# Loading the fields of a logic network in the order of need, into places still empty, with weights earlier in the queue

### Which function is being tuned?

```python
x_not = jnp.take(field_vectors, not_idx, axis=1)                      # not_idx = [2, 3]
t = jnp.tanh(jax.nn.relu(x_not @ Wn1 + bn1) @ Wn2 + bn2)
iv = field_vectors.at[:, not_idx, :].set(t)
def pair_fuse(pairs, W1, b1, W2, b2):
    v = jnp.concatenate([iv[:, pairs[:, 0]], iv[:, pairs[:, 1]]], axis=-1)
    return jax.nn.relu(v @ W1 + b1) @ W2 + b2
and_out = pair_fuse(and_pairs, Wa1, ba1, Wa2, ba2)                    # and_pairs = [[0, 1], [2, 3]]
or_out  = pair_fuse(or_pairs, Wo1, bo1, Wo2, bo2)                     # or_pairs = [[4, 5]]
processed = jnp.zeros((8,)).at[and_pairs.reshape(-1)].set(1.0).at[or_pairs.reshape(-1)].set(1.0)
remaining = 1.0 - processed
sum_res = and_out.sum(axis=1) + or_out.sum(axis=1) + jnp.einsum('bfh,f->bh', iv, remaining)
return sum_res / (and_pairs.shape[0] + or_pairs.shape[0] + remaining.sum())
```

### What was edited?

SyncE's list of loads is put in another order. Before, five halves of other fields stood ahead of the weights of step 4 (second pair) and step 5 of layer 0, and all eight fields were loaded by the end of layer 1. Now one field stands there, one goes with layer 0's last weights and layer 1's first, one with layer 1's later ones, two with layer 2, and two with the OR and output layers. VectorE works out at the start, from all indices, which field is needed when (first the members of the AND pairs, then those of OR, then the rest) and gives each a place; the engines then read the places from a table instead of computing them in registers. Four of the seven fields land in a place of the tiles that is still empty, so that their load need not wait for a landing half. The ring of raw weight pairs in layers 0 and 1 has five members instead of three. The second negated field is no longer loaded a second time and copied to a spare place; the spare field (it counts only if both negated indices are the same) is loaded late and turned into place 1. The turning of fields, the sum over the remaining fields and the first half of the output's finish move to other points of VectorE's program.

```diff
...
-SLOTS = 5
+SLOTS = 7
+SPARE = FIELDS
+NOT_RING = (0, 1, 2, 5, 6)
...
-                fill((layer, step, p), n % 3, 1 if layer else NQ, pair_of(layer, last, p))
+                fill((layer, step, p), NOT_RING[n % len(NOT_RING)], 1 if layer else NQ, pair_of(layer, last, p))
...
+    def __init__(self, eng):
         self.eng = eng
-        raw = [self.register() for _ in range(2)]
-        eng.load(raw, not_idx)
-        self.raw = [eng.snap(r) for r in raw]
-        self.n0 = self.small(self.raw[0] & (FIELDS - 1))
-    def second_index(self):
-        self.n1 = self.small(self.raw[1] & (FIELDS - 1))
-        self.second = self.small(ne(self.n0, self.n1))
-    def field1(self):
-        return self.small(self.n1 * self.second + ne(self.n0, 1) * (1 - self.second))
-    def prepare(self):
-        self.p1 = self.small(self.swap0(self.n1) + 1 - self.second)
-    def spare(self):
-        reg = self.register()
-        self.eng.reg_mov(reg, self.second * FIELDS + 1)
-        return self.eng.snap(reg, min_val=1, max_val=FIELDS + 1)
-    def register(self):
-        Slots.made += 1
-        return self.eng.alloc_register(f"slots_{Slots.made}")
+    def load(self, src, n):
+        regs = []
+        for _ in range(n):
+            Fields.made += 1
+            regs.append(self.eng.alloc_register(f"field_{Fields.made}"))
+        self.eng.load(regs, src)
+        return [self.small(self.eng.snap(r)) for r in regs]
...
-    raws = [wraw[:, 2 * s:2 * s + 2, :] for s in range(3)] + [hid[:, 12:14, :], hid[:, 14:16, :]]
+    scratch = xt[:, 5 * BLK, :]
+    def piece(at, n, rows=None):
+        flat = scratch[:, at:at + n * (rows or 1)]
+        return flat.rearrange("p (a b) -> p a b", b=n) if rows else flat
+    hit = piece(0, FIELDS, FIELDS)
+    grid = piece(64, FIELDS, FIELDS + 1)
+    grid_b = piece(136, FIELDS, FIELDS + 1)
+    key, place, rem, need = (piece(208 + FIELDS * n, FIELDS) for n in range(4))
+    count = piece(240, FIELDS + 1)
+    same = piece(249, 1)
+    last_field = xt[:, (FIELDS - 1) * BLK:FIELDS * BLK, :]
+    raws = ([wraw[:, 2 * s:2 * s + 2, :] for s in range(3)] + [hid[:, 12:14, :], hid[:, 14:16, :]]
+            + [last_field[:, 0:2, :], last_field[:, 2:4, :]])
...
-    half_land = [half_view(land[:, n * HB:(n + 1) * HB, :]) for n in range(2)]
+    def landing(s, half):
+        at = half * HB
+        if s in (2, 3, FIELDS - 1):
+            return half_view(land[:, at:at + HB, :])
+        place_at = (0 if s == SPARE else s + 1) * BLK + at
+        return half_view(xt[:, place_at:place_at + HB, :])
...
-        def field_half(q, field):
-            if q == 0:
+        def field_half(s, half):
+            if s == 2 and half == 0:
                 sp.wait_ge(pairs_done, 1)
-            if q >= 2:
-                sp.wait_ge(transposed, 2 * BLK // 2 + 2 * (q - 2) + 2)
-            load_half(sp, field, q % 2, half_land[q % 2], half_landed[q % 2])
-        slots = Slots(sp, not_idx)
-        load_half(sp, slots.n0, 0, not_land[0], not_landed[0])
+            elif s == 3:
+                sp.wait_ge(transposed, turned(2, half, 1))
+            elif s == FIELDS - 2:
+                sp.wait_ge(w_lo_ready, pair_of(1, 6, 1) + 1)
+            elif s == FIELDS - 1:
+                sp.wait_ge(x_lo_ready, pair_of(2, 6, 2 * half + 1) + 1)
+            elif s == SPARE:
+                sp.wait_ge(x_lo_ready, X_OUT0)
+                sp.wait_ge(rest_step, BLK // 2)
+            load_half(sp, fields[s - 2], half, landing(s, half), half_landed[s, half])
+        registers = Fields(sp)
+        negated = registers.load(not_idx, 2)
+        load_half(sp, negated[0], 0, not_land[0], not_landed[0])
         load_weights(0, 0, 1)
-        slots.second_index()
-        field1 = slots.field1()
-        load_half(sp, field1, 0, not_land[2], not_landed[2])
+        load_half(sp, negated[1], 0, not_land[2], not_landed[2])
         load_weights(0, 1, 0)
-        load_half(sp, field1, 1, not_land[3], not_landed[3])
+        load_half(sp, negated[1], 1, not_land[3], not_landed[3])
         load_weights(0, 1, 1)
-        load_half(sp, slots.n0, 1, not_land[1], not_landed[1])
         load_weights(0, 4, 0)
-        slots.prepare()
-        fields = [slots.field(s) for s in range(2, FIELDS)]
-        def halves(first, last):
-            for q in range(first, last):
-                field_half(q, fields[q // 2])
-        halves(0, 5)
+        load_half(sp, negated[0], 1, not_land[1], not_landed[1])
         load_weights(0, 4, 1)
         load_weights(0, 5, 0)
-        halves(5, 6)
+        sp.wait_ge(order_ready, 3)
+        fields = registers.load(field_at[0:1, 2:SPARE + 1], SPARE - 1)
+        field_half(2, 0)
+        field_half(2, 1)
         load_weights(0, 5, 1)
         load_weights(0, 6, 0)
-        halves(6, 7)
         load_weights(0, 6, 1)
         load_weights(1, 0, 0)
+        field_half(3, 0)
         load_weights(1, 0, 1)
-        halves(7, 8)
         load_weights(1, 1, 0)
+        field_half(3, 1)
         load_weights(1, 1, 1)
         load_weights(1, 4, 0)
-        halves(8, 12)
         load_weights(1, 4, 1)
+        field_half(4, 0)
         load_weights(1, 5, 0)
-        for half in range(2):
-            field_half(12 + half, field1)
+        field_half(4, 1)
         load_weights(1, 5, 1)
         load_weights(1, 6, 0)
         load_weights(1, 6, 1)
-        spare = slots.spare()
-        for half in range(2):
-            sp.wait_ge(transposed, 2 * BLK // 2 + 26 + 2 * half)
-            at = half * HB
-            sp.dma_start(xt[:, bass.ds(spare * BLK + at, HB), :], hid[:, BLK + at:BLK + at + HB, :]
-                         ).then_inc(spare_landed, DMA)
         for step in (0, 1, 4, 5, 6):
             for p in range(PER_STEP[2]):
                 if (step, p) == (0, 3):
-                    sp.wait_ge(spare_landed, 2 * DMA)
+                    sp.wait_ge(sums_ready, sums_before(1, 4, 1) + 1)
+                    sp.wait_ge(x_lo_ready, pair_of(1, 3, 1) + 1)
                 load_weights(2, step, p)
+                if step in (1, 4) and p % 2 == 1:
+                    field_half(5 if step == 1 else 6, p // 2)
...
+            if n < OR0 + 2:
+                field_half(FIELDS - 1, n - OR0)
...
+            if n in (OUT0 + 2, OUT0 + 3):
+                field_half(SPARE, n - OUT0 - 2)
...
+        for n, first in enumerate((8, 7, 6, 3, 5, 4, 2, 1)):
+            nc.gpsimd.memset(need[:, n:n + 1], float(first)).then_inc(constants_ready, 1)
+        for n in range(FIELDS + 1):
+            nc.gpsimd.memset(count[:, n:n + 1], float(n)).then_inc(constants_ready, 1)
...
-        slots = Slots(pool, not_idx)
-        slots.second_index()
-        slots.prepare()
-        pool.wait_ge(rem_ready, 1)
-        for s in range(FIELDS):
-            nc.gpsimd.tensor_copy(coef[:, s:s + 1], rem[:, bass.ds(slots.field(s), 1)]
-                                  ).then_inc(coef_ready, 1)
...
-        slots = Slots(act, not_idx)
-        member = {}
+        for first, src in ((0, not_idx), (2, and_pairs.rearrange("(o a) b -> o (a b)", o=1)), (6, or_pairs)):
+            n = src.shape[1]
+            act.dma_start(idx_i[:, first:first + n], src.to_broadcast([P, n])).then_inc(idx_landed, DMA)
...
-                    if layer == 1 and p == 0 and step == 1:
-                        slots.second_index()
-                    if layer == 1 and p == 0 and step > 0:
-                        find_member(slots, member, step - 1)
+                    if layer == 1 and p == 0 and step == 3:
+                        act.wait_ge(order_ready, 2)
+                        member = Fields(act).load(place_of[0:1, 2:FIELDS], FIELDS - 2)
...
+            s, rest_of = divmod(turns[0], 4)
+            s += 2
+            half, p = divmod(rest_of, 2)
+            turns[0] += 1
             if p == 0:
-                dve.wait_ge(half_landed[q % 2], QUADS * (q // 2 + 1))
-            blk = q % 2 * HB + 2 * p
-            if q < 12:
-                to = xt[:, (2 + q // 2) * BLK + blk:(2 + q // 2) * BLK + blk + 2, :]
-            else:
-                dve.wait_ge(c_ready, (5 if q == 12 else 6) * HB)
-                dve.wait_ge(x_lo_ready, pair_of(1, 4, 1) + 1)
-                to = hid[:, BLK + blk:BLK + blk + 2, :]
-            transpose_pair(half_land[q % 2], 2 * p, to)
+                dve.wait_ge(half_landed[s, half], QUADS)
+                if 5 <= s < FIELDS:
+                    dve.wait_ge(transposed, turned(s - 1, 1, 1))
+                elif s == SPARE:
+                    dve.wait_ge(rest_step, BLK)
+            at = (1 if s == SPARE else s) * BLK + half * HB + 2 * p
+            transpose_pair(landing(s, half), 2 * p, xt[:, at:at + 2, :])
...
+        def order_fields():
             steps = [0]
             def then(ins):
                 steps[0] += 1
-                ins.then_inc(step_sem, 1)
-                dve.wait_ge(step_sem, steps[0])
-            dve.wait_ge(idx_landed, 2 * DMA)
+                ins.then_inc(order_step, 1)
```

(134 more changed lines are left out.)

73 lines of the change are left out of this document (39 added, 34 removed).

### What did one profiled run look like?

The page is one execution under the profiler, slowest core; times in us unless marked ns, Lnnn a source line. Parts: engine busy times, 40 slices in busy tenths (PEclk is TensorE's granted clock), DMA queues, the critical chain, the costliest instruction groups (busy, mean ns, idle before and its releaser), DMA issues.

```text
span 549.6 us, 6214 instructions
## 1 busy us (share of the span) xinstructions
PE 503.7 (92%) x2124; PEld 407.6 (74%) x2124; DVE 355.9 (65%) x357; ACT 222.5 (40%) x265; POOL 105.6 (19%) x132
## 2 busy tenths in 40 slices
PE   6873985999899799999999999999999999999985
PEld 2653764888687677888888888888888888887864
DVE  2644874778688784566557665969787864448433
ACT  3032442564453756254444453542223254434330
POOL 0296411003100001897525200000000000000000
PEclk9786988799999999999999999999999999999988
DMA  8999996779999839987738422233323322332503
GB/s 192 221 188 222 215 217 129 155 185 193 221 210 246 234 108 233 226 129 127 104 86 178 122 78 76 78 115 87 106 93 99 94 99 96 96 106 84 155 1 76
DMA packets 76767, 78.04 MB, mean 142 GB/s; under 512 B 10896, under 2 KB 49856, under 8 KB 76480
## 3 DMA queue, kind: packets, MB, share of 16 engines
q1 hardware_dynamic: 66112, 60.31, 44.8%
q0 software_dynamic: 10304, 16.81, 18.4%
q10 hardware_dynamic: 320, 0.52, 0.3%
HBM read 73.43 MB, written 2.10 MB: 137 GB/s over the span
## 4 chain that ended last, share of the span: by engine, by line
PE 66%; DMA 12%; DVE 6%; SPq 6%; ACT 3%; issue 2%; ACTq 2%; POOL 1%; DVEq 1%
PE acc L860 66%; DMA w_raw<-in_L_rec_Wn 12%; SPq L272 3%; SPq L249 2%; DVE w_lo L668 2%; DVE x_lo L676 2%; POOL w_raw L394 1%; ACTq L152 1%; ACT w_hi L526 1%; DVE w_lo L671 1%; ACT w_hi L528 1%; DMA w_raw<-in_L_rec_Wa 1%; DVE tiles L844 1%; DVE tiles L840 1%; ACT tiles L560 1%
## 5 line engine op out<-in xcount | busy, mean ns | idle before, releaser
L860 PE MATMUL acc<-x_hi,w_hi 128*128 128x512 f32 x704 | 280.6, 401 | 38.6 <-DVE x_lo L676 34.8
L860 PE MATMUL acc<-x_lo,w_hi 128*128 128x512 f32 x704 | 278.5, 396 | 0.0
L860 PE MATMUL acc<-x_hi,w_lo 128*128 128x512 f32 x704 | 277.9, 395 | 0.0
L860 PEld LDWEIGHTS acc<-x_hi,w_hi 128*128 128x128 f32 x704 | 135.6, 193 | 73.6 <-issue 45.3
L860 PEld LDWEIGHTS acc<-x_hi,w_lo 128*128 128x128 f32 x704 | 135.0, 192 | 28.8
L860 PEld LDWEIGHTS acc<-x_lo,w_hi 128*128 128x128 f32 x704 | 135.2, 192 | 28.0
L528 ACT CAST w_hi<-w_raw 128x1024 fp32r<-128x1024 f32 x51 | 53.5, 1049 | 181.9 <-PE acc L860 122.9
L671 DVE TENSOR_TENSOR w_lo<-w_raw,w_hi 128x1024 fp32r<-128x1024 f32 x51 | 62.2, 1220 | 71.9 <-ACT w_hi L528 71.8
L676 DVE TENSOR_TENSOR x_lo<-tiles,x_hi 128x1024 fp32r<-128x1024 f32 x68 | 82.8, 1218 | 0.0
L668 DVE TENSOR_TENSOR w_lo<-w_raw,w_hi 128x512 fp32r<-128x512 f32 x60 | 38.7, 686 | 57.7 <-ACT w_hi L526 57.7
L534 ACT CAST x_hi<-tiles 128x1024 fp32r<-128x1024 f32 (+1 forms) x68 | 71.2, 1047 | 4.3 <-DVE tiles L635 4.3
(11 more groups left out here) (46 smaller groups left out, 157.6 us busy)
## 6 DMA issues: line engine op xcount, KB each, us to landing
landing<-in_r_field_vectors SPq DMA_DIRECT2D x56, 256.0 KB, 6.5
w_raw<-in_L_rec_Wo SPq DMA_DIRECT2D x64, 128.0 KB, 2.7
w_raw<-in_L_rec_Wa SPq DMA_DIRECT2D x60, 128.0 KB, 3.0
w_raw<-in_L_rec_Wa POOLq DMA_DIRECT2D x48, 128.0 KB, 5.4
w_raw<-in_L_rec_Wn SPq DMA_DIRECT2D x10, 512.0 KB, 4.8
w_raw<-in_L_rec_Wn SPq DMA_DIRECT2D x36, 128.0 KB, 5.8
tiles<-in_r_field_vectors SPq DMA_DIRECT2D x16, 256.0 KB, 7.6
w_raw<-in_L_rec_Wn POOLq DMA_DIRECT2D x32, 128.0 KB, 8.2
```

The lines of the kernel that those rows point to most:

```text
L860: return nc.tensor.matmul(banks[:, b, :], w[:, b * P:(b + 1) * P], x_tile, start=start, stop=stop, skip_group_check=True)
```

### How fast was the old version?

| | |
|---|---|
| median of 3 runs | 552.68 us (552.62 to 559.29) |
| the profiled execution: time, span | 551.39 us, 549.6 us |
| TensorE matmuls (PE) | 503.7 us busy, 92% |
| TensorE weight loads (PEld) | 407.6 us, 74% |
| VectorE (DVE) | 355.9 us, 65% |
| ScalarE (ACT) | 222.5 us, 40% |
| GpSimd (POOL) | 105.6 us, 19% |
| DMA | 78.04 MB, mean 142 GB/s |
| mean granted TensorE clock | 0.962 |

### What did the forecast say?

TensorE bounds the kernel once fed; in the first 100 us transfers set the pace. Gains of about 23, 7 and 1 us, less 3 to 4 us for a later start, sum to about 27 us: 525 us, 80% range 511 to 541.

### Faster or slower?

Faster: a run takes 4.5% less time than it did.

The changed kernel takes 529.71 us (median of 4 runs, 527.72 to 531.69) against 553.25 us before: ratio 0.955, 95% interval 0.947 to 0.963. The profiled execution took 528.93 us, its span is 527.1 us, against 549.6 us. The kernel before, measured again beside each group of runs, took 553.3 to 556.4 us there; the ratios are to the one measured beside, and compare runs better than medians do.

What follows compares the result with a forecast made beforehand.

Steps and rivals of the forecast that it cites:

- largest term: First 100 us: new field order and five raw pairs bring weights earlier, about 23 us back of about 47 us lost.
- two small ones: Between 100 and 212 us about 7 us back; at the start 3 to 4 us lost to VectorE's index steps.
- about 23 us back before 100 us: Before 100 us, mainly layer 0: one field ahead of the fifth step's weights and five raw pairs return about 23 us.
- The term of layer 1, "about 7 us": Between 100 and 212 us: fewer field halves and a table instead of ScalarE register arithmetic return about 7 us.
- The ring of five raw pairs: Layer 0: five raw pairs instead of three let the fifth step's weights come early, within the about 23 us.
- The late start, "3 to 4 us": Before the first transposition: some 26 VectorE steps of about 0.25 us, partly hidden behind loads, lose 3 to 4 us.
- The forecast's way to the other side: Accumulating chains hold layer 0, late start paid in full, late field turns stall VectorE's weight splits: ending at 556 us.
- 1 us for the finish: At the output's finish: spreading it returns about 1 us.

### Why was the prediction right?

The forecast was 525 us, faster; measured were 529.7 us. The direction and its cause held. The sum held less well than its total tells. Its largest term was too large by more than half, two small ones had in part the wrong owner, and 2.7 us that nobody had booked came back late in the kernel; that the total came within 5 us is partly luck.

Places in time are told here by joins: after steps 3, 4 and 5 of layers 0 and 1 VectorE adds a finished set of accumulator banks to an output half, once each.

**The main cause: field loads left the space ahead of weights in one queue.** SyncE issues weights and fields in program order. Before, the 20 DMAs of five field halves held it from 37.6 to 72.8 us, and the weights for the second pair of layer 0's step 4 left at 72.9 us; they then still had to land and be summed before TensorE could use them. The changed kernel issues them at 30.6 us, and step 4 takes 10.61 us from join to join instead of 20.45 us: an idle stretch of TensorE of 6.5 us is gone, and its matmuls take 3.3 us less, at a mean granted clock of 1.00 instead of 0.75. With only the five field halves put back ahead of those weights, the kernel took 538.9 us, 9 us more, and that step 18.5 us.

Before, SyncE spent 19.6 of those 35.2 us waiting for VectorE to turn a half out of the landing buffer. The delay does not hang on that wait: with the halves put back into empty places there was no such wait, issuing twelve loads in a row took 25.9 us instead, and the weights left at 71.0 us.

With two more fields and 2 MB of loads whose content is not used put back through the rest of layers 0 and 1 (and three raw weight pairs), the kernel took 547.2 us, and with the old register work as well 546.2 us. By the ratios to the kernel before (0.983 and 0.979, against 0.955 for the changed kernel) this gives back 13 to 15 us of the 25 us gained. In these two runs layer 1 took 87.9 and 85.3 us, the changed kernel 77.7 us, the kernel before 84.5 us. So field traffic together with three raw pairs is enough to make layer 1 as long as it was, and overshoots it. Three raw pairs with late fields left it at 78.0 us; five raw pairs with the full traffic were not run.

The Trainium skill says on its page "DMA: Bandwidth & Descriptors", section "Queues, rings and completion order", that each DMA engine takes the descriptors of one ring in order and goes round between the queue rows that have work. The first half agrees with the weights issued behind the five halves here: those of step 4's second pair landed 5.4 us after issue (median of four), and 2.8 us in the run with three raw pairs, where no field was around them; most of their delay, though, came before they were issued. For the second half: with field 2, the first field after the negated ones, held back in SyncE's queue, the sums in GpSimd's queue landed 6.4 to 7.0 us after issue instead of 8.8 to 10.1 us, as taking turns would have it.

**The step that was mis-sized: "about 23 us back before 100 us".** It put down 23 of the 34 us lost there, beside the first loads, to the fields' order. With the 3 to 4 us that the forecast took off for a later start, some 19.5 us were to come back; 10.8 us did by the matmuls of the first 100 us, and 12.1 us up to the join after step 5, of which 9.8 us are step 4. Up to the join after layer 0's step 3, at 84.2 us before and 82.2 us after, the order of the fields decides little. In the six changed kernels with one field there that join lies between 81.6 and 82.9 us, also with three raw pairs, with the index work moved, and with field 2 held back; in the three with five halves ahead between 83.8 and 85.4 us. By the chain of waits, what holds this stretch are the two negated fields, the first weights and the sums in a row: a raw pair is loaded, split, summed by an accumulating load that lands 8 to 11 us later, and split again.

Two runs shortened one stall there: with field 2 held back the one before step 2 fell from 6.1 to 2.9 us, and with the indices loaded later step 1 started at 34.9 us instead of 38.0 us. They had new stalls of 2.8 and 3.4 us before that join. In both, field 2 was issued at 53 to 55 us instead of 41.2 us and met the sums of step 3, of which four landed 6.3 and 7.9 us after issue instead of 3.9 us. No run left field 2 out of this stretch, and none moved the twelve bias loads that GpSimd issues between the sums (6.6 us on the chain); which link sets the 82 us is not settled.

**The term of layer 1, "about 7 us", had the right size and in part the wrong owner.** From join to join layer 1 gained 6.8 us. The forecast put it down to fewer field loads and to the table of places that replaced register arithmetic, since the chain of before runs through 3.4 us of that work on ScalarE. With the register arithmetic put back alone the kernel took 531.5 us (ratio 0.959, against 0.955) and layer 1 still 77.7 us; put back together with the field traffic it added nothing (546.2 against 547.2 us). A row on the chain tells that this work ended last once, not that its removal is worth its length: behind it stood two sums in a row, of 9.2 and 9.5 us in the kernel before.

**The ring of five raw pairs shows no gain.** The forecast let it share in the gain. With three raw pairs the weights of step 4 and 5 were asked for at 68.7 us and the kernel took 529.5 us. In the kernel with the five halves ahead nearly the same time of issue, 71.0 us, cost 8 us in that step: there fields were still in transit, the sum could start only at 80.7 us instead of 73.2 us and took 9.0 us. With the halves ahead the number of raw pairs did not matter either: that step took 18.5 us with five, and 17.5 and 19.0 us in the two runs with three. What counts in this step is not the number of raw pairs but what moves beside and ahead of the load.

**The late start, "3 to 4 us", was real at step 1 and gone by step 3.** Step 1 started at 38.0 us instead of 34.0 us, 4 us later, as forecast. But the VectorE steps on the indices were not the reason: moved behind the first turns, they left step 1 at 38.4 us. Moving the three index loads away from the start brought it to 34.9 us. From 3 to 10 us they cost a quarter of the bytes: 1.14 MB moved with them, 1.52 MB without. How much of that lead reaches the end is open: the kernel took 527.2 us (interval of the ratio 0.946 to 0.954 against 0.947 to 0.963), and in its profiled execution, at 530.3 us, a new stall of 3.4 us took most of the lead back; the other four took 526.6 to 527.4 us.

**The forecast's way to the other side did not come.** Its first part, that the chain of sums and not field traffic holds layer 0, fits the first 82 us in the main, though it was not shown link by link; step 4 was held by field traffic. Its second, that late field turns would stall VectorE's splits, was not borne out: between 212 and 500 us both kernels did 1272 matmuls at full clock, though the DMA share went from 0.47 to 0.56 (before, then after: us, busy time of PE, PEld, DVE, ACT and POOL with instructions, clock, DMA share, GB/s).

```profile
212.00:500.00 288.00, 288.00 (x1272) 238.45 (x1272) 188.31 (x188) 120.55 (x138) 59.53 (x72) 1.00 0.47 113
```

```profile
212.00:500.00 288.00, 288.00 (x1272) 238.50 (x1271) 210.46 (x200) 119.74 (x139) 42.40 (x49) 1.00 0.56 130
```

That is the other half of the cause: three fields, loaded from 261 us on, went where transfers had room. (A fourth was moved to 191 to 205 us.)

**Open.** After layer 1's last join the kernel gained 3.7 us, of which the traces show two stalls of before at the start of layer 2 (0.6 and 1.1 us) and one of 0.8 us beside the finish of the first output half; the forecast had 1 us for the finish. None of these was put back alone. Between the run with all that traffic back (547.2 us) and the kernel before measured beside it (556.4 us) lie 9 us: 2 MB of field loads, the copy of 2 MB and the order of VectorE's work were left as changed, and the share of each is not settled.

### What carries over to other kernels?

In a queue that is served in order, look not at how busy the DMA engines are but at what stands ahead of the load that the next stall waits for; here, field loads put back ahead of and between the weights cost 13 to 15 of the 25 us gained, and the stretch that took up three fields (212 to 500 us, DMA share 0.47 before) lost nothing. Ask also whether the issuing engine waits for a free buffer in front of that load, as SyncE did for 19.6 us. Do not book a stretch's whole loss to one cause: read which wait ends last at each stage boundary, and use such boundaries (here the bank joins) rather than fixed windows, since a stall removed ahead of a chain of dependent transfers can come back further on, as in two runs here. The length of a row on the chain of waits is not what its removal is worth: 3.4 us of register work on it were worth nothing that shows.

### What did the runs show of the hardware?

Three small index loads, spread to 128 partitions, held up large loads that were under way in another queue: 1.14 MB instead of 1.52 MB between 3 and 10 us, and step 1 of the kernel 3 us later. The DMA engines were not busy with them: between 4 and 7 us the DMA share was 0.35 with the index loads and 0.94 without. What held the large loads back is not shown.

SyncE's issue of one field DMA took 0.34 us at the start and 3.61 us for the 28th load of its queue, at 23 us, without waiting for a semaphore. Twelve field DMAs in a row took 25.9 us to issue in the run with the five halves ahead. So a long run of loads holds the issuing engine, and every later load in its program. Two pieces of the chain of the kernel before, the second and the 28th load of SyncE (start us, us, what):

```profile
3.66 0.34 SPq L249
...
23.27 3.61 SPq L249
```

After the idle stretch of 6.5 us in step 4 of the kernel before, TensorE's matmuls followed each other every 0.43 us, the lower of its two clock levels, and some us later every 0.23 us, the higher. Over that step, from join to join, the mean granted clock was 0.75; in the changed kernel, without the stall, it was 1.00.
